# Weights through ScalarE's queue, inputs through SyncE's, graph 0 turned by halves, orders and PSUM banks planned anew, in a two-layer graph attention kernel

## The diff under test

The weights (w0T, w0, w1T, w1, w2T, w2) are all loaded from ScalarE's queue, and x and adj of the graphs, in their order, from SyncE's. In graph 0 the transposes of the normalised rows, and their copies out of PSUM, are done for each half of the nodes by itself; the fold of w0T comes after them. Several helpers of ScalarE and VectorE that did both tiles now do one, so that their calls can be interleaved. Which of two engines does a copy is chosen anew in many places (`TURNS_BY_VECTOR`, `wh_out(3)`, `self_loops`, `xl1b_out`, `xl2_out`), and all lists and bank numbers are new. The amount of arithmetic is the same, but for `keep_busy`: 10 + 4 products where there were 10 + 3 + 2.

```diff
-TURNS_BY_VECTOR = {(0, 0), (0, 2), (1, 1), (1, 2), (1, 3), (3, 1)}
+HALVES = (0,)
+TURNS_BY_VECTOR = {(0, 1), (0, 2), (1, 0), (1, 2), (1, 3), (2, 2), (2, 3), (3, 3)}
...
+        def hT_half_out(eng, g, t, b):
+            if g >= 2:
+                eng.wait_ge(wh_ps, count(g - 2, T))
+            eng.wait_ge(hT_ps[0], h_turned(0, g, t))
+            relu(eng, hT[0][g % 2][:, :, t * P:(t + 1) * P], bank[b][:, 0:NN].rearrange("p (c n) -> p c n", c=KC)).then_inc(hT_ready[0][g], 1)
...
             load_x0(sp, 0)
             load_x0(sp, 1)
             load_x(sp, 1)
+            load_adj(sp, 0)
+            load_x(sp, 2)
             load_x(sp, 3)
-            load_adj(sp, 0)
-            load_wT(sp, 1)
+            load_adj(sp, 1)
             load_adj(sp, 2)
-            load_adj(sp, 1)
+            load_adj(sp, 3)
             load_b2(sp)
-            load_x(sp, 2)
-            load_adj(sp, 3)
-            load_w(sp, 2)
-            load_w(sp, 1)
-            load_wT(sp, 2)
...
             load_vec(act)
             load_wT(act, 0)
             load_w(act, 0)
-            hT_out(act, 0, 0, 1)
-            prelu_0(0, 0, 5)
-            prelu_0(0, 1, 5)
+            load_wT(act, 1)
+            load_w(act, 1)
+            load_wT(act, 2)
+            load_w(act, 2)
+            hT_half_out(act, 0, 0, 0)
+            hT_half_out(act, 0, 1, 1)
+            hT_out(act, 0, 1, 5)
+            prelu_0(0, 0, 6)
+            prelu_0(0, 1, 6)
...
-            stats_of(0, 0)
-            mean_of(0, 0)
-            centre(dve, 0, 0)
-            wa_out(0, 0)
-            stats_of(0, 1)
-            mean_of(0, 1)
-            centre(dve, 0, 1)
+            stats_of(0, 0, 0)
+            stats_of(0, 0, 1)
+            mean_of(0, 0, 0)
+            mean_of(0, 0, 1)
+            centre(0, 0, 0)
+            centre(0, 0, 1)
+            wa_out(0, 2)
+            stats_of(0, 1, 0)
+            stats_of(0, 1, 1)
+            mean_of(0, 1, 0)
+            mean_of(0, 1, 1)
+            centre(0, 1, 0)
+            centre(0, 1, 1)
+            stats_of(0, 2, 0)
+            cols_0(0, 3, 4)
+            stats_of(0, 2, 1)
             far_of(dve, 0)
...
+            def turn_half(g, t, b, *before):
+                if (g, t) == (0, 0):
+                    pe.wait_ge(const_ready, 1)
+                free(before)
+                pe.wait_ge(centred[g], t + 1)
+                for c in range(KC):
+                    last = turn(bank[b][:, c * P:(c + 1) * P], h[0][g % 2][:, t, c * P:(c + 1) * P])
+                last.then_inc(hT_ps[0], 1)
...
             keep_busy(7, 10)
-            fold(0, 0, 0)
-            fold(0, 1, 0)
-            turn_h(0, 0, 1)
-            keep_busy(0, 3, (wa_ready, 1))
-            wh_tile(0, 0, 2)
-            wh_tile(0, 1, 3)
-            turn_h(0, 1, 4)
-            spread_0(0, 5)
-            fold(1, 0, 6)
+            turn_half(0, 0, 0)
+            turn_half(0, 1, 1)
+            fold(0, 0, 2)
+            fold(0, 1, 2)
+            keep_busy(7, 4)
+            wh_tile(0, 0, 3)
+            wh_tile(0, 1, 4)
+            turn_h(0, 1, 5)
+            spread_0(0, 6)
             wh_tile(1, 0, 7)
-            wh_tile(1, 1, 0, (wa_ready, 1))
-            fold(1, 1, 6)
-            hp(0, 1, (hT_ready[0][0], 1))
-            spread_0(1, 4, (hT_ready[0][1], 1))
-            turn_h(0, 2, 5, (y0_ready, 2))
-            turn_h(0, 3, 2, (cols0_ready, 2), (wh_ready[0], 1))
-            keep_busy(1, 2, (pos_ready, 1))
+            wh_tile(1, 1, 0, (hT_ready[0][0], 1))
+            turn_h(0, 2, 1, (hT_ready[0][0], 2))
+            fold(1, 0, 2, (wa_ready, 1))
+            spread_0(1, 5, (hT_ready[0][1], 1))
+            hp(0, 6, (y0_ready, 2))
...
```

The tail of TensorE's list, before and after:

```diff
-            turn_2(2, 0, 3, (y2_ready, 6))
-            turn_2(2, 1, 4, (y_ready, 3))
-            spread_2(3, 7, (h2T_ready, 15))
-            out_2(2, 0, 6, (p2T_ready, 4))
-            out_2(2, 1, 5, (h2T_ready, 16))
+            turn_2(2, 0, 5, (h2T_ready, 13))
+            turn_2(2, 1, 7, (h2T_ready, 14))
+            spread_2(3, 2, (h2T_ready, 15))
+            out_2(2, 0, 4, (y_ready, 4))
+            out_2(2, 1, 3, (y2_ready, 6))
```

More of the change, by code:

```diff
@@ L171, in self_loops, with h_turned @@
             eng.tensor_tensor(own, own, no_self[:].unsqueeze(1).to_broadcast([P, T, P]), ALU.mult).then_inc(loops_ready[g], 1)
[L173 to L187, removed]
+        def h_turned(n, g, t=T - 1):
+            return g + 1 + (0 if n else sum(i < g or (i == g and t == T - 1) for i in HALVES))
         def hT_out(eng, n, g, b):
@@ L396, in prelu_1, with exp_1 @@
                 act.wait_ge(cols1_ready, count(g, T))
[L397 to L401, removed]
+                act.activation(y1[slot(g, hd, Y1_SLOTS)][:, t, :], src1[g % 2][:, hd, :], ACT.Prelu,
+                               bias=cols1[g][:, 1, hd, t:t + 1], alpha=SLOPE).then_inc(y1_ready, 1)
+            def exp_1(g, hd, t):
                 y = y1[slot(g, hd, Y1_SLOTS)]
[L403 to L406, removed]
+                act.wait_ge(s1_ready, count(g * H + hd, T, t + 1))
+                act.activation(y[:, t, :], y[:, t, :], ACT.Exp, bias=shift1[g][:, hd, t:t + 1], scale=-1.0,
+                               accum_out=den1[g][:, hd, t:t + 1]).then_inc(p1_ready, 1)
             def elu_exp(g, hd, b):
@@ L450, in _ @@
+            hT_out(act, 1, 0, 1)
+            prelu_0(2, 0, 6)
+            prelu_0(2, 1, 6)
+            hT_out(act, 0, 3, 0)
             exp_0(2, 0)
             exp_0(2, 1)
+            xl1a_out(act, 0, 0, 2)
             wh_out(act, 2, 0, 3)
[L453 to L456, removed]
+            wh_out(act, 2, 1, 4)
+            xl1a_out(act, 0, 1, 5)
+            prelu_0(3, 0, 3)
+            prelu_0(3, 1, 3)
+            hT_out(act, 1, 1, 2)
@@ new lines, in _ @@
+            prelu_1(0, 1, 1)
+            exp_1(0, 0, 0)
+            exp_1(0, 0, 1)
+            prelu_1(0, 2, 0)
+            prelu_1(0, 2, 1)
+            exp_1(0, 1, 0)
+            xl1b_out(act, 0, 0, 3)
+            prelu_1(0, 3, 0)
+            exp_1(0, 1, 1)
+            prelu_1(0, 3, 1)
+            xl1b_out(act, 0, 1, 3)
+            hp_out(3, 6)
+            exp_1(0, 2, 0)
+            exp_1(0, 2, 1)
+            exp_1(0, 3, 0)
+            prelu_1(1, 0, 0)
+            exp_1(0, 3, 1)
@@ new lines, in _ @@
+            prelu_1(1, 0, 1)
+            xl1a_out(act, 1, 0, 4)
+            p1T_out(act, 0, 0, 7)
+            prelu_1(1, 1, 0)
+            xl1a_out(act, 1, 1, 5)
+            prelu_1(1, 1, 1)
+            exp_1(1, 0, 0)
+            elu_exp(0, 0, 3)
+            prelu_1(1, 2, 0)
+            hT_out(act, 1, 3, 4)
+            exp_1(1, 0, 1)
+            exp_1(1, 1, 0)
+            prelu_1(1, 2, 1)
+            exp_1(1, 1, 1)
+            elu_exp(0, 1, 2)
+            p1T_out(act, 0, 3, 7)
+            xl1b_out(act, 2, 0, 6)
@@ new lines, in _ @@
+            prelu_1(1, 3, 0)
+            xl1b_out(act, 2, 1, 6)
+            elu_exp(0, 2, 5)
+            exp_1(1, 2, 0)
+            prelu_1(1, 3, 1)
+            elu_exp(0, 3, 7)
+            exp_1(1, 2, 1)
+            prelu_1(2, 0, 0)
+            exp_1(1, 3, 0)
+            exp_1(1, 3, 1)
+            prelu_1(2, 0, 1)
+            p1T_out(act, 1, 1, 6)
+            prelu_1(2, 1, 0)
+            prelu_1(2, 1, 1)
+            prelu_1(2, 2, 0)
+            exp_1(2, 0, 0)
+            exp_1(2, 0, 1)
@@ L504, in _ @@
+            prelu_1(2, 2, 1)
+            elu_exp(1, 0, 5)
+            exp_1(2, 1, 0)
+            prelu_1(2, 3, 0)
+            exp_1(2, 1, 1)
+            elu_exp(1, 1, 7)
+            prelu_1(2, 3, 1)
+            xl2_out(act, 0, 0, 2)
+            exp_1(2, 2, 0)
+            xl2_out(act, 0, 1, 0)
+            elu_exp(1, 2, 4)
+            exp_1(2, 2, 1)
+            p1T_out(act, 2, 0, 2)
+            prelu_1(3, 0, 0)
+            prelu_1(3, 0, 1)
+            elu_exp(1, 3, 6)
             prelu_2(0, 0, 2)
-            prelu_1(2, 3)
@@ L539, in _ @@
[L539 to L543, removed]
+            prelu_1(3, 1, 0)
+            exp_1(2, 3, 0)
+            elu_exp(2, 0, 7)
+            exp_1(2, 3, 1)
+            xl1b_out(act, 3, 0, 3)
+            xl1b_out(act, 3, 1, 3)
+            prelu_1(3, 1, 1)
+            elu_exp(2, 1, 2)
+            exp_1(3, 0, 0)
+            exp_1(3, 0, 1)
+            prelu_1(3, 2, 0)
+            exp_1(3, 1, 0)
@@ new lines, in _ @@
+            exp_2(0, 0, 6)
+            exp_2(0, 1, 7)
+            elu_exp(2, 2, 4)
+            prelu_1(3, 2, 1)
+            prelu_1(3, 3, 0)
+            exp_1(3, 1, 1)
+            exp_1(3, 2, 0)
+            prelu_2(1, 0, 5)
+            prelu_1(3, 3, 1)
+            prelu_2(1, 1, 5)
+            p1T_out(act, 3, 0, 6)
+            exp_1(3, 2, 1)
+            exp_1(3, 3, 0)
+            elu_exp(2, 3, 2)
+            p1T_out(act, 3, 1, 6)
+            elu_exp(3, 0, 5)
+            exp_2(1, 0, 4)
@@ L556, in _ @@
-            exp_2(3, 1, 0)
+            elu_exp(3, 3, 6)
+            xl2_out(act, 3, 0, 1)
```

(230 more changed lines are left out.)

437 lines of the change are left out of this document (115 added, 322 removed).

## The computation

```python
h = jnp.maximum(_layernorm(x), 0.0)
Wh = h @ W
e = leaky(s_i[:, :, None] + s_j[:, None, :])          # s = Wh @ a1, Wh @ a2, slope 0.2
attention = softmax(where(adj > 0, e, -9e15), axis=1)
x = x + leaky(attention @ Wh)                         # layer 0, one head

h = jnp.maximum(_layernorm(x), 0.0)
mask = (adj > 0) | eye
h = elu(gat(h, mask, W1, att_src1, att_dst1, b1))     # 4 heads of 128 features, concatenated
x = x + gat(h, mask, W2, att_src2, att_dst2, b2)      # one head of 256 features
# gat: xl = x @ W; e = leaky(asrc[s] + adst[d]); attn = softmax over s; out = attn^T @ xl + bias
```

## Where the time went without the edit

| | |
|---|---|
| time, median of 3 runs | 102.79 us (102.53 to 103.56) |
| span of the profiled execution, slowest core | 100.5 us |
| spans of the 8 cores | 98.7 to 100.5 us |
| TensorE busy | 93.6 us (93%) |
| VectorE busy | 75.2 us (75%) |
| ScalarE busy | 68.1 us (68%) |
| GpSimd busy | 19.6 us (20%) |
| DMA | 8.13 MB; mean share 0.9 or more up to about 20 us |

### Its profile

How to read it: one execution, slowest core, us unless ns; L and a number is a source line. 1 busy time by engine, 2 the same in 40 slices (tenths; PEclk the granted TensorE clock), 3 DMA queues, 4 the chain that set the end, 5 groups by cost and what they waited for, 6 DMA issues and landing times.

```text
span 100.5 us, 1852 instructions; the slowest of 8 cores (98.7 to 100.5 us)
## 1 busy us (share of the span) xinstructions
PE 93.6 (93%) x474; PEld 75.9 (76%) x475; DVE 75.2 (75%) x303; ACT 68.1 (68%) x198; POOL 19.6 (20%) x34
## 2 busy tenths in 40 slices
PE   6959999979999999989999999999999999998970
PEld 2247779858878996858888889888778888886550
DVE  0146246898686898889899999999989878970751
ACT  0402017293677999999599999998999968525410
POOL 4014494428200750520800000000000000000000
PEclk9999999999999999999999999999999999999999
DMA  2999999920004100070006000060000100111033
GB/s 55 156 245 343 308 282 192 257 101 0 7 2 152 57 3 0 2 202 13 3 2 197 11 0 0 2 194 24 3 0 0 52 0 0 52 59 52 0 104 104
DMA packets 4889, 8.13 MB, mean 81 GB/s; under 512 B 624, under 2 KB 2832, under 8 KB 4880
## 3 DMA queue, kind: packets, MB, share of 16 engines
q1 hardware_dynamic: 4320, 7.49, 25.9%
q10 hardware_dynamic: 560, 0.53, 2.2%
HBM read 6.96 MB, written 1.06 MB: 80 GB/s over the span
## 4 chain that ended last, share of the span: by engine, by line
PE 72%; DVE 8%; ACT 7%; DMA 5%; issue 4%; ACTq 0%; DVEq 0%
PE bank L903 16%; PE bank L973 14%; PE bank L962 13%; PE bank L861 12%; PE bank L996 7%; PE bank L925 5%; DMA w0T_raw<-w0T 5%; ACT y L398 2%; DVE y L630 2%; PE bank L882 2%; PE bank L880 2%; PE bank L867 1%; ACT pos L388 1%; ACT y L405 1%; ACT hT L149 1%
## 5 line engine op out<-in xcount | busy, mean ns | idle before, releaser
L903 PE MATMUL bank<-w_sb,hT 128*128 128x258 f32 (+2 forms) x96 | 24.6, 404 | 0.5 <-ACT hT L149 0.5
L903 PEld LDWEIGHTS bank<-w_sb,hT 128*128 128x128 f32 x96 | 18.7, 202 | 4.0 <-issue 0.9
L405 ACT ACTIVATE y<-y,shift 128x256 f32<-128x256 f32 x32 | 15.9, 508 | 0.0
L973 PE MATMUL bank<-w_sb,h2T 128*128 128x258 f32 x64 | 15.9, 383 | 0.0
L962 PE MATMUL bank<-p1T,xl 128*128 128x256 f32 x64 | 15.8, 382 | 0.0
L398 ACT ACTIVATE y<-src,cols 128x256 f32<-128x256 f32 x32 | 14.1, 508 | 0.0
L973 PEld LDWEIGHTS bank<-w_sb,h2T 128*128 128x128 f32 x64 | 11.8, 190 | 1.7 <-issue 0.2
L962 PEld LDWEIGHTS bank<-p1T,xl 128*128 128x128 f32 x64 | 11.5, 190 | 1.9 <-issue 0.6
L619 DVE CUSTOM_DVE_ANT_0 y<-y,far 128x256 f32<-128x256 f32 x32 | 12.7, 443 | 0.0
L861 PE MATMUL bank<-ident,y 128*128 128x128 f32 x80 | 11.9, 277 | 0.6 <-DVE y L630 0.6
L861 PEld LDWEIGHTS bank<-ident,y 128*128 128x128 f32 x80 | 9.4, 141 | 3.4 <-DVE y L630 1.7
(11 more groups left out here) (63 smaller groups left out, 138.4 us busy)
## 6 DMA issues: line engine op xcount, KB each, us to landing
src<-columns SPq DMA_DIRECT2D x4, 512.0 KB, 3.8
adj_sb<-adj SPq DMA_DIRECT2D x4, 256.0 KB, 8.8
w_sb<-w SPq DMA_DIRECT2D x2, 512.0 KB, 12.3
out<-x_sb SPq DMA_DIRECT2D x8, 128.0 KB, 1.7
x_sb<-x SPq DMA_DIRECT2D x3, 256.0 KB, 6.6
w1T_raw<-w1T SPq DMA_DIRECT2D x1, 512.0 KB, 8.4
w2T_raw<-w2T SPq DMA_DIRECT2D x1, 512.0 KB, 13.1
x_sb<-x SPq DMA_DIRECT2D x2, 128.0 KB, 3.6
```

The costliest lines, as they stand in the source:

```text
L405: act.activation(y[:, t, :], y[:, t, :], ACT.Exp, bias=shift1[g][:, hd, t:t + 1], scale=-1.0, accum_out=den1[g][:, hd, t:t + 1]).then_inc( ...
L903: last = pe.matmul(dst, hT[n][g % 2][:, c, t * P:(t + 1) * P], w[n][:, c, columns], start=(c == 0), stop=(c == KC - 1))
L973: last = pe.matmul(bank[b][:, 0:2 + D], h2T[g % 2][:, hd, t * P:(t + 1) * P], w[2][:, hd, :], start=(hd == 0), stop=(hd == H - 1))
```

## Forecast, written ahead of the run

TensorE was taken to bound the kernel, with only head, early middle and tail able to move: 102.8 + 0.8 (head) - 2.0 (early middle) = 101.6 us, tail nothing; range 98.9 to 104.4.

## Measured

Slower: a run takes 3.0% more time than it did.

| | before | after |
|---|---|---|
| time, median (range) | 103.18 us (102.53 to 104.30, 4 runs) | 106.56 us (105.27 to 106.86, 4 runs) |
| ratio to before | | 1.030 (95% interval 1.021 to 1.039) |
| profiled execution, time / span of its slowest core | - / 100.5 us | 106.4 us / 104.2 us |
| spans of the 8 cores | 98.7 to 100.5 us | 101.0 to 104.2 us |
| VectorE busy, slowest core | 75.2 us | 77.4 us |

The kernel is 3.0% slower. The 101.6 us of the forecast (98.9 to 104.4) missed it on the other side.

The account below looks back on a forecast made before the run.

Parts of the forecast that it names:

- New orders can give nothing from 45 to 91.5 us: From 45.0 to 91.5 us TensorE is busy for 46.48 of 46.50 us, so reordering gains nothing there; no term charged.
- The early middle: From 20 to 30 us and just after: earlier x2 and weights, and wh(3) off ScalarE, give back about 2.0 us.
- The head: Start of the kernel: graph 0 turned before w0T's fold, four dummy products; projections start near 11.8, not 10.5; costs 0.8 us.
- The slower case of the forecast: Loads queued behind w0 bring x0 and w0 1.5 us late, VectorE's early list becomes the wait: 105.1 us; slower 0.24.
- The loads: Early middle: x2 earlier, behind 0.75 MB of others, and early weights through a second queue, within the 2.0 us given back.
- The tail: From 91.5 to 97.6 us: graphs 2 and 3 stay a chain through ScalarE and VectorE; nothing expected from it.

## Afterwards

### Why the prediction was wrong

The kernel became slower by 3.0% (106.56 against 103.18 us; ratio 1.021 to 1.039) because the new GpSimd list puts four additions of b2 and two products that mask self loops behind the last rstd (the scale of a layer norm, which GpSimd computes). They run as one bunch from 47.8 to 55.3 us. VectorE's instructions that meet them take up to 3.7 times as long (0.40 us became 1.49), VectorE comes about 3.4 us late, and TensorE, which it feeds, is left idle for 2.8 us on the slowest core and for 1.8 to 3.1 us on the eight. With the additions alone moved forward in GpSimd's list the kernel took 1.005 of the time before (0.9996 to 1.011), and with the mask products as well 1.0035 (0.998 to 1.009). So about 2.5 of the 3.0% are this bunch.

- **"New orders can give nothing from 45 to 91.5 us."** This is the step that failed. It was read off a TensorE that was busy for 46.48 of 46.50 us. That says that nothing is to be gained there; I took it to say that nothing is to be lost, and charged no term for the stretch. After the change TensorE was busy for 7.04 of the 10 us from 50 to 60. A saturated engine is saturated because others deliver in time, and in the kernel before VectorE, 75% busy over the whole, was busy for 5.96 of 6 us from 50 to 56: it had nothing to spare. The full diff has the four additions and the mask products in one block at the end of GpSimd's list, and I didn't price that list at all, because GpSimd was busy for a fifth of the span.
- **The early middle, -2.0 us.** The forecast was that earlier loads and moved copies would close TensorE's gaps between 20 and 30 us and give back 2.0 us. This missed as well. The stretch itself did fill up: TensorE was busy for 10.00 us with 62 instructions (58 to 64 on the eight cores), before for 9.41 with 50 (47 to 50). But that was lost on either side of it: 47 against 51 from 10 to 20 (40 to 48 against 51 to 58 on the eight cores), and 106 against 113 from 30 to 50. By 50 us the count is 240 against 239. No run of the new lists showed a gain at the end: 1.0035 of before with the additions and mask products early, 103.79 us beside 103.99 with no additions at all (no interval). Part of the 1.0035 is the price of early additions, as TensorE was idle there for 0.8 to 1.3 us from 30 to 44 us, before for 0.4 to 0.6. What else gives the time back was not isolated.
- **The head, +0.8 us.** The forecast was that turning graph 0 before the fold of w0T, and four dummy products for three, would let the first projections start near 11.8 us instead of 10.5. They started at 8.44 to 10.85 us on the eight cores (10.62 on the slowest), before at 8.47 to 10.29 (10.29 on the slowest). On the slowest cores the first eight ended alike, at 13.70 and 13.75 us; on the median core they started 1.1 us later than before (10.13 against 9.06). So the start was put about 1 us too late, and what the head costs is left open. The turns of the centred rows were put at 7.3 us from a core whose second half of x0 was the latest of the eight (taken up at 6.03 us, on the others at 3.90 to 5.50); they began at 5.23 to 6.74 us.
- **The slower case of the forecast** was 105.1 us, if the later weights (four loads of 512 KB, 2.0 MB where the forecast had 1.9) share the DMA engines with x0 and w0 and bring them 1.5 us late. Near in its number, wrong in its mechanism: the second half of x0 was taken up at 4.00 to 5.52 us on the eight cores, before at 3.90 to 6.03, and w0 landed at 8.4 to 10.6 us, before at 8.4 to 9.8. It also named VectorE's early list as the new wait. VectorE did become the wait, but at 50 us, because GpSimd held it up.
- **The loads.** That x2 came earlier was right (it landed at about 12.3 us, before at 15.3) and worth little. What I had not seen is that a load order and the lists that consume it are one thing: the new loads alone, under the old lists, made the kernel 1.017 of before (1.011 to 1.023), as GpSimd's conversion of graph 1 stood behind the adjacency of graph 2, which now lands later; VectorE waited up to 2.7 us for it. With those two conversions exchanged, the wait was gone and the time was 102.86 us beside 103.99 for before (no interval).
- **The tail, no change.** TensorE was idle for 3.83 to 3.92 us in the last 12 us of each core's span, before for 3.62 to 3.66. The tail became 0.2 us longer, and the forecast of nothing holds.

Four additions and one mask product bunched in the kernel before cost 1.25% (0.2 to 2.3), in the middle half of what the bunch costs after. The stretching of VectorE's instructions is the same (1.48 us), but TensorE was idle for 1.4 us from 44 to 62 us, against 1.8 to 3.1. How much of the difference is the new lists, how much the second mask product, and how much the half clock that two of the eight cores showed afterwards is left open.

The Trainium skill bears on the mechanism. Its page "SBUF — State Buffer", section "Who interferes with whom", says that GpSimd and VectorE share one pair of SBUF ports as an exclusive lock, which VectorE takes for instructions with two inputs in SBUF (against a GpSimd instruction that reads SBUF) and for single-input ones in a two-port mode, which tensor_scalar can enter; that whichever issues first has the pair for its whole instruction; and that instructions with at most one SBUF input outside those modes are not held up. By that rule the trace agrees: y<-y,far (two SBUF inputs) went from 0.40 to 1.49 us, y<-y,rden and e<-e (tensor_scalar, SBUF to SBUF) from 0.59 to 2.02 for two and from 0.28 to 0.75, while the copy of 512 columns out of PSUM took 0.68 us in the midst of an addition, as it does elsewhere. On all eight cores the held instructions ended at a fixed distance behind the GpSimd instruction that they met, 0.28 us with two inputs and 0.14 to 0.15 us with one, as a wait for its end would have it, and where a VectorE instruction of this kind was under way first, the addition took 1.91 us, the later ones 1.3 to 1.5. That the two tensor_scalar ran in a two-port mode is not shown by any run.

### What to carry to other kernels

Price every list that a diff reorders, above all that of an engine with idle time: calls that nothing waits for, put behind a late wait, don't vanish, they all run at the moment when that wait ends, and what matters is whom they meet there. A stretch in which the bottleneck engine is 100% busy can't be sped up by reordering, but it can be broken by one; ask which engine feeds it, how full that one is, and which idle engine can hold that one up. And when loads are reordered, check each in-order list that waits for them for a call that now stands behind a later arrival.

### What the runs showed of the hardware

- VectorE held up by GpSimd: 128x256 float32 instructions of 0.40 us took 1.01, 1.48 or 1.49 us beside GpSimd additions of 1.3 to 1.5 us each (128x512 float32), in the kernel after and in the old kernel with the bunch, and 0.80 us beside a mask product of 0.85 us (128x256 bfloat16). On all eight cores of both kernels they ended 0.28 us behind the GpSimd instruction that they met; single-input instructions that were held ended 0.14 to 0.16 us behind it. Instructions that read PSUM kept their time (0.68 us for 512 columns).
- After 2.8 us of idleness TensorE's granted clock on core 7 stayed at 1.00 to 57 us, was 0.50 from 58 to 60, and came back at 61. On core 1 it fell too, after 3.1 us. Cores 4, 5 and 6 idled for 2.9 to 3.1 us and kept 1.00. Gaps of the same length thus brought the fall on two cores and not on three.
- In the head the granted clock differs from core to core and run to run. In the old kernel with the bunch, core 4 had 0.56 over the stretch from 10 to 20 us, with 38 instructions; the eight cores of the unchanged kernel had 0.90 to 1.00 and 51 to 58. That core was the slowest of its run, so a part of its time is the head's and not the bunch's. The column doesn't tell all: on core 0 of the unchanged kernel it reads 1.00 throughout, while the first eight projections took 3.25 us and the next eight 1.85.
